# Mamba stages: residual in DRAM, paired products over eight buffers, 16 of 64 units weighed by GpSimd

## The edit

The residual is kept in DRAM and only two chunks of it are in SBUF: each chunk is stored once scaled, and loaded again ahead of its output. The products with B are made two units at a time by one GpSimd instruction, into eight buffers. GpSimd weighs 16 of 64 units, in all four blocks, six units behind its products instead of three. The rows of x_proj go into a part of the gate's buffer instead of one of their own, with the waits that this needs.

```diff
-SCANS, TERMS, PRODUCTS = 4, 3, 4
-LENT = [i < 3 * NS and i % 4 == 2 for i in range(UNITS)]
+SCANS, TERMS, PRODUCTS = 4, 8, 4
+LENT = [i % 4 == 2 for i in range(UNITS)]
+LAG = 6
...
-        xd = s.sb("xd", [XD, CH])
+        xd = gate[0:XD, EB - 1, :]
...
+            def store_res(c):
+                sp.wait_ge(res_ready, KD * (c + 1))
+                sp.dma_start(res_d[:, :, at(c)], res[:, c % 2, :, :]).then_inc(res_stored, 16)
+
+            def load_res(g):
+                r, b, c = CHUNKS[g]
+                if g < 2:
+                    sp.wait_ge(res_stored, 16 * NCH)
+                else:
+                    for m in range(KD):
+                        w = tile["out", g - 2, m]
+                        sp.wait_ge(work_free[w % 2], w // 2 + 1)
+                sp.dma_start(res[:, g % 2, :, :], res_d[:, :, at(b * BCH + (BCH - 1 - c if runs[r][3] else c))])\
+                  .then_inc(res_loaded[g % 2], 16)
+
+            store_res(0)
+            store_res(1)
             store_rows(0)
             for n in range(0, NS, 2):
                 spread(0, n)
+            store_res(2)
+            store_res(3)
             for g in range(NC):
+                load_res(g)
...
                         sp.wait_ge(product_ready, own((g + 1) * UNITS - NS + n + 2))
+                        sp.wait_ge(product_lent, lent((g + 1) * UNITS - NS + n + 2))
                         spread(g + 1, n)
...
                     dve.wait_ge(kept, (g + 1) // 2 * (UNITS // 2))
+                    dve.wait_ge(kept_lent, (g + 1) // 2 * sum(LENT) - sum(LENT[UNITS - LAG:]))
+                if CHUNKS[g][2] and i == UNITS - LAG:
                     dve.wait_ge(kept_lent, (g + 1) // 2 * sum(LENT))
...
             def center(c):
                 dve.wait_ge(ln_mean, c + 1)
-                dve.tensor_tensor(res[:, :, at(c)], x[:, :, at(c)], stat(c, 0).unsqueeze(1).to_broadcast([P, KD, CH]),
+                if c >= 2:
+                    dve.wait_ge(res_stored, 16 * (c - 1))
+                dve.tensor_tensor(res[:, c % 2, :, :], x[:, :, at(c)], stat(c, 0).unsqueeze(1).to_broadcast([P, KD, CH]),
                                   ALU.subtract).then_inc(ln_centered, 1)
...
             def add_res(g, m):
-                if m == 0 and g < NCH:
-                    dve.wait_ge(res_ready, KD * (g + 1))
+                if m == 0:
+                    dve.wait_ge(res_loaded[g % 2], 16 * (g // 2 + 1))
...
+                if m == EB - 1:
+                    act.wait_ge(stored, 16 * min(g + 2, NC))
                 act.wait_ge(work_ready[w % 2], w // 2 + 1)
                 act.activation(gate[:, m, :], bank(w), ACT.Copy).then_inc(work_free[w % 2], 1)
...
-                act.activation(xd[:], bank(w)[0:XD], ACT.Copy).then_inc(work_free[w % 2], 1)
+                if g == 0:
+                    act.wait_ge(xn_ready, 2)
+                if g >= 2:
+                    act.wait_ge(y_ready, EB * (g - 1))
+                act.activation(xd, bank(w)[0:XD], ACT.Copy).then_inc(work_free[w % 2], 1)
...
-            def term(g, i):
+            def terms(g, i):
...
-                n = i % NS
+                n, slot = i % NS, unit % TERMS
...
-                    pool.wait_ge(scanned, unit - TERMS + 1)
-                pool.tensor_tensor(dbu[:, unit % TERMS, :], dx[:, g % 2, i // NS, :], bc[:, 2 * n, :], ALU.mult)\
-                    .then_inc(dbu_ready, 1)
+                    pool.wait_ge(scanned, unit - TERMS + 2)
+                pool.tensor_tensor(dbu[:, slot:slot + 2, :], dx[:, g % 2, i // NS, :].unsqueeze(1).to_broadcast([P, 2, CH]),
+                                   bc[:, 2 * n:2 * n + 3:2, :], ALU.mult).then_inc(dbu_ready, 2)
...
-                    if i >= TERMS and LENT[i - TERMS]:
-                        weigh_lent(g * UNITS + i - TERMS)
-                    term(g, i)
+                    if i % 2 == 0:
+                        if (g or i >= LAG) and LENT[(i - LAG) % UNITS]:
+                            weigh_lent(g * UNITS + i - LAG)
+                        terms(g, i)
```

More of the change, by code:

```diff
@@ L281, in mixers @@
                                                           s.sem("rms_rstd_ready"))
-        xn_ready, res_ready = s.sem("xn_ready"), s.sem("res_ready")
+        xn_ready, res_ready, res_stored = s.sem("xn_ready"), s.sem("res_ready"), s.sem("res_stored")
+        res_loaded = [s.sem("res_loaded0"), s.sem("res_loaded1")]
+        res_d = core.nc.dram_tensor(f"{first}_res", (P, KD, T), F32, kind="Internal").ap()
         work_ready = [s.sem("work_ready0"), s.sem("work_ready1")]
@@ L598, in scale_xn @@
                 dve.wait_ge(rms_rstd_ready, c + 1)
-                dve.tensor_tensor(xn[:, :, at(c)], res[:, :, at(c)],
+                dve.tensor_tensor(xn[:, :, at(c)], res[:, c % 2, :, :],
                                   rms_rstd[c % 2].unsqueeze(1).to_broadcast([P, KD, CH]), ALU.mult).then_inc(xn_ready, 1)
             def add_res(g, m):
-                if m == 0 and g < NCH:
-                    dve.wait_ge(res_ready, KD * (g + 1))
+                if m == 0:
+                    dve.wait_ge(res_loaded[g % 2], 16 * (g // 2 + 1))
                 for other in (tile["out", g, 0], tile["out", g, 1]):
@@ L607, in add_res @@
                 w = tile["out", g, m]
-                dve.tensor_tensor(y[g % 2][:, m, :], bank(w), tokens(res, m, g), ALU.add).then_inc(work_free[w % 2], 1)
+                dve.tensor_tensor(y[g % 2][:, m, :], bank(w),
+                                  res[:, g % 2, m, ::-1] if runs[CHUNKS[g][0]][3] else res[:, g % 2, m, :], ALU.add).then_inc(work_free[w % 2], 1)
             def scale_y(g, m):
@@ L661, in square_x @@
                     act.wait_ge(ln_var, c - 1)
-                act.activation(squares[c % 2], res[:, :, at(c)], ACT.Square).then_inc(ln_squared, 1)
+                act.activation(squares[c % 2], res[:, c % 2, :, :], ACT.Square).then_inc(ln_squared, 1)
             def rms_of(c):
@@ L667, in rms_of @@
                     act.wait_ge(xn_ready, c - 1)
+                if c == 3:
+                    act.wait_ge(stored, 16)
                 act.activation(rms_rstd[c % 2], stat(c, 1), ACT.Ln, bias=consts["eps"][:, 1:2], scale=1.0 + EPS)\
@@ L845, in scale_res @@
                 for k in range(KD):
-                    pool.tensor_tensor(res[:, k, at(c)], res[:, k, at(c)], ln_rstd[c % 2], ALU.mult).then_inc(res_ready, 1)
+                    pool.tensor_tensor(res[:, c % 2, k, :], res[:, c % 2, k, :], ln_rstd[c % 2], ALU.mult).then_inc(res_ready, 1)
             def begin_pad(g):
@@ L938, in _ @@
                         scale_in(CHUNKS[g][0], 1, (i - 11) // 2)
+            for i in range(UNITS - LAG, UNITS):
+                if LENT[i]:
+                    weigh_lent((NC - 1) * UNITS + i)
             for e in range(EB):
@@ L2527, in program @@
             with core.scope() as s:
-                res = s.sb("res", [P, KD, T])
+                res = s.sb("res", [P, 2, KD, CH])
                 xn = s.sb("xn", [P, KD, T])
```

## What the kernel has to compute

```python
def one_direction(x, norm_w, mixer_params, normf):        # layer 0; x is already layer-normed
    residual = x
    hidden = mamba(rmsnorm(residual, norm_w), *mixer_params)
    return rmsnorm(hidden + residual, normf)
# mamba: conv and silu give x_t, a softplus gives dt_t, x_proj gives the rows B_t and C_t
dA = jnp.exp(dt_t[..., None] * A)
h = dA * h + (dt_t * x_t)[..., None] * B_t[:, None, :]
y = jnp.einsum('ben,bn->be', h, C_t)
# y + x * D, times silu(z), then the output projection
```

## The kernel as it stood

| | |
|---|---|
| median of 3 runs | 2972.33 us |
| the profiled execution: its time, its span | 2969.15 us, 2967.0 us |
| busy share of the span: TensorE, VectorE, ScalarE, GpSimd | 83%, 64%, 45%, 51% |
| first Mamba stage | from about 4 us, first scan at 66.1 us, last near 1015 us |
| VectorE's idle time before scans, 60 to 1010 us: decay of ScalarE, product of GpSimd | 21.2 us, 10.6 us |
| GpSimd's copy of one column to `state` (L905) | 222 ns |
| DMA of the B and C rows (`s_bc<-fwd_rows`), 1024 KB | 4.7 us to landing |

### Its profile

The page is one execution under the profiler, slowest core; times in us unless marked ns, Lnnn a source line. Parts: engine busy times, 40 slices in busy tenths (PEclk is TensorE's granted clock), DMA queues, the critical chain, the costliest instruction groups (busy, mean ns, idle before and its releaser), DMA issues. The chain is left out here.

```text
span 2967.0 us, 26152 instructions
## 1 busy us (share of the span) xinstructions
PE 2473.0 (83%) x8044; PEld 1105.3 (37%) x8044; DVE 1911.9 (64%) x2565; ACT 1321.1 (45%) x2058; POOL 1527.2 (51%) x1344
## 2 busy tenths in 40 slices
PE   7888989889887787768888629999779899778978
PEld 3333333323332232323333418888533333223322
DVE  2999999999999733766663320000239999994334
ACT  4656556565564443215555202222045565543333
POOL 2999999999999621300000140000429999993010
PEclk9999999999999999869999769999779999999989
DMA  4031230320312000253220234444330311200000
GB/s 184 1 114 63 77 115 4 118 105 18 114 37 78 0 21 4 93 69 44 35 32 2 85 126 165 185 181 171 101 146 10 114 60 56 114 1 20 0 8 29
DMA packets 72193, 215.13 MB, mean 73 GB/s; under 512 B 14043, under 2 KB 39270, under 8 KB 53494
## 3 DMA queue, kind: packets, MB, share of 16 engines
q1 hardware_dynamic: 65380, 180.85, 18.6%
q10 hardware_dynamic: 3602, 24.22, 2.4%
q0 software_dynamic: 3072, 8.39, 0.8%
HBM read 187.80 MB, written 25.43 MB: 72 GB/s over the span
## 5 line engine op out<-in xcount | busy, mean ns | idle before, releaser
L895 POOL TENSOR_TENSOR s_dbu<-s_dx,s_bc 128x512 f32<-128x512 f32 x768 | 970.5, 1292 | 47.3 <-DVE s_psum L561 43.9
L480 PE MATMUL s_psum<-s_hc,ident 128*128 128x512 f32 x1536 | 832.8, 632 | 180.8 <-DVE s_hc L581 169.2
L764 ACT ACTIVATE s_psum<-s_dt,s_a_neg 128x512 f32<-128x512 f32 x768 | 521.6, 688 | 589.7 <-DVE s_hc L581 588.7
L480 PEld LDWEIGHTS s_psum<-s_hc,ident 128*128 128x128 f32 x1536 | 257.9, 192 | 695.5 <-DVE s_hc L581 507.3
L581 DVE TENSOR_TENSOR s_hc<-s_psum,s_bc 128x512 f32<-128x512 f32 x624 | 419.8, 673 | 0.4 <-issue 0.4
L561 DVE TENSOR_TENSOR_SCAN s_psum<-s_psum,s_state,s_dbu 128x512 f32<-128x512 f32 x312 | 395.1, 1277 | 18.6 <-ACT s_psum L764 12.7
L561 DVE TENSOR_TENSOR_SCAN s_psum<-s_psum,s_dbu 128x512 f32<-128x512 f32 x312 | 381.3, 1222 | 22.0 <-ACT s_psum L764 13.6
L1814 ACT ACTIVATE s_probs<-s_banks 128x512 f32<-128x512 f32 (+3 forms) x384 | 169.6, 492 | 204.5 <-PE s_banks L1637 162.2
L163 POOL TENSOR_TENSOR s_pair<-s_res 128x512 f32<-128x512 f32 x8 | 10.1, 1268 | 413.0 <-issue 402.5
L2205 POOL DMA_INDIRECT s_rows_in<-moe_out_rows,s_place x32 | 30.4, 951 | 358.6 <-DMA moe_out_rows<-s_ys 349.1
L2184 ACT ACTIVATE s_hidden<-s_banks,s_w 128x256 f32<-128x256 f32 x184 | 77.2, 471 | 302.1 <-PE s_banks L2007 302.1
(11 more groups left out here) (295 smaller groups left out, 3340.5 us busy)
## 6 DMA issues: line engine op xcount, KB each, us to landing
s_bc<-fwd_rows SPq DMA_DIRECT2D x64, 1024.0 KB, 4.7
s_bc<-m_rows SPq DMA_DIRECT2D x32, 1024.0 KB, 4.8
s_w<-in_moe_w SPq DMA_DIRECT2D x23, 1028.0 KB, 7.1
s_w<-in_moe_w ACTq DMA_DIRECT2D x23, 1024.0 KB, 5.4
qk_parts<-s_parts SPq DMA_DIRECT2D x48, 128.0 KB, 1.9
s_stack_q<-qk_parts SPq DMA_DIRECT2D x48, 128.0 KB, 4.9
s_stack_k<-qk_parts SPq DMA_DIRECT2D x48, 128.0 KB, 7.8
moe_in_rows<-s_zero SPq DMA_DIRECT2D x1, 5888.0 KB, 18.9
```

What stands on the lines that cost most here:

```text
L480: pe.matmul(psum[:, SCANS + block_no % 2, :], consts["ident"][:], hc[:, unit % PRODUCTS, :], start=(n == 0), stop=(n == NS - 1)).then_inc( ...
L764: act.activation(psum[:, unit % SCANS, :], dt[:, g % 2, i // NS, :], ACT.Exp, scale=a_neg[CHUNKS[g][0]][:, i:i + 1]).then_inc(decay_ready, 1)
L895: pool.tensor_tensor(dbu[:, unit % TERMS, :], dx[:, g % 2, i // NS, :], bc[:, 2 * n, :], ALU.mult)\
```

## Measured

The edit cost 2.1% of the run time.

The changed kernel takes 3035.61 us (median of 4 runs, 3033.35 to 3037.65) against 2972.23 us: the ratio is 1.0213, interval 1.0195 to 1.0231. It is slower by 63 us; 2962 us was predicted.

A forecast was written before the change was run, and what follows sets the result against it. GpSimd, at 110.8 to 113.7 us a chunk, was to become the limit in the Mamba loops. From 2972 us, the loops save 40 and the two fronts lose 30: 2962 us, range 2925 to 3005.

The forecast's parts named there:

- Fronts lose 30 us: At the start of the two Mamba stages, waits for residual stores were to lose 30 us over both stages.
- centering chunk 2 waits for chunk 0's store: First front: squaring moves from 20.5 to near 31.5 us, with ScalarE's first pad copies behind it: 11 us lost.
- chunk 3 likewise: Front: centering chunk 3 waits for a store after the scaling that begins at 45.3 us, about 4 us more lost.
- A pair saves the fixed cost of one instruction, 0.11 to 0.2 us: GpSimd's products with B: 64 of 1.292 us become 32 pairs, saving 3.5 to 6.4 us a chunk.
- GpSimd busy 110.8 to 113.7 us a chunk and so the limit, VectorE 111.1: Mamba loops: lending takes 2.7 us a chunk from VectorE, leaving 111.1; GpSimd at 110.8 to 113.7 becomes the limit.
- Eight buffers should halve the five idle us a chunk of VectorE: Mamba loops: VectorE's five idle us a chunk halve, giving a chunk of about 115.5 us, 3.3 us saved.
- the 40 us that the loops were to win: Mamba loops of both stages: 3.3 us saved a chunk, 40 us over twelve chunks.
- The sum: Whole kernel, from busy times per chunk and the fronts: 2972 - 40 + 30 = 2962 us.
- The prediction's way to the other side: GpSimd's pair costs fully twice a product: over 117 us a chunk, about 3005 us in all; slower overall had 0.34.

## Afterwards

### Why the prediction was wrong

The forecast was 2962 us, faster by 10; the kernel takes 3035.6, slower by 63.

**The main cause is two costs of like size.** Keeping the residual in DRAM lengthens the fronts of the two Mamba stages: done alone in the kernel before it cost 30.6 us. Letting GpSimd weigh units of the last block too lengthens the loops: with the four lent units of that block given back to VectorE the changed kernel took 2997.7 us instead of 3035.6, 38 us less. What is left of the change, pairs over eight buffers with the lag of six, wins about 4 us, which is near the spread of the runs (2997.7 with 12 lent against 3001.9 for the residual alone).

**Fronts lose 30 us: right.** The argument was that centering chunk 2 waits for chunk 0's store and ScalarE does the first pad copies behind it, and chunk 3 likewise. A store of 512 KB took a median of 3.1 us, where some 4 were estimated. The squaring came at 30.46 us instead of 20.54 (31.5 was forecast), the first scan 17.6 us later, and between the stages, where the second front lies, 12.7 us were lost: 30.3 together.

**A pair saves the fixed cost of one instruction, 0.11 to 0.2 us: right in kind, a little low.** 2.362 us against 2 x 1.292 saves 0.22 us. With each pair split in two the kernel took 26 us more.

**GpSimd busy 110.8 to 113.7 us a chunk and so the limit, VectorE 111.1: right for GpSimd's size, 2 low for VectorE.** They measured 891.84 / 8 = 111.5 and 904.07 / 8 = 113.0 us, so VectorE stayed the busier. Over the eight chunks it did lose 32 weighings of 0.673 us, but its 16 scalings of y took 29.8 us in all instead of 19.3; with the pairs split they took 19.4.

**"Eight buffers should halve the five idle us a chunk of VectorE": this step failed.** The idle time grew from 4.8 to 8.5 us a chunk, and a chunk took 121.9 us (975.3 / 8) instead of 115.5. With it failed the 40 us that the loops were to win: they lost 35. The step took the products for the only thing of GpSimd's that others wait for. The buffers did what they were for: VectorE's waits for products, 10.6 us of the first stage before, are gone. But a weighing that is lent has no such slack: `hs` is one buffer, and TensorE adds the units in order. In the last block GpSimd also makes the next chunk's steps, and just behind it the gating, and its queue is in order. One weighing, followed in the trace, stood behind two products of those steps and a pair of 2.35 us, and TensorE stood 3.06 us for it. TensorE waited 110.3 us of the first stage for GpSimd's weighings (6.4 before), in gaps up to 4.1 us; 53.7 of them lie behind weighings of the last block, and with that block given back 42.9 us were left in all. Behind the gap of 3.06 us its granted clock was 0.57 of full speed over 8 us, and two matmuls took 1.9 to 2.1 us instead of 1.02.

From there it reaches the others. ScalarE copies TensorE's projections in the same queue as the decays, and waited 80.6 us for them in the first stage (4.0 before; 17.6 with the last block given back). VectorE waited 32.9 us for decays (21.2 before), and 20.8 us for GpSimd to free `hs` (none before).

**Amount was the wrong measure.** The sum compared busy times per chunk. With 12 units lent as before the change, but four of them in the last block and none in the one ahead of it, GpSimd has the same work, and the kernel took 3030.9 us instead of 2997.7. The place of the lent work costs 33 us; its amount, 16 instead of 12, about 5, which is near the spread of the runs.

**The lag of six units is a part of it, not a cause by itself.** With 16 lent, four units behind instead of six took 15.6 us off (TensorE's wait 110.3 to 51.2 us); with 12 lent, none in the last block, only 4.3.

What was not separated: which of GpSimd's own 14 instructions in the last block and just behind it costs how much, as none of them was moved. GpSimd also stands waiting for ScalarE's logarithm near there, 28.3 us in the first stage; that is not what the last block's weighings add, for with them given back it stood 28.6 us, and the loops took 5.4 us less than in the kernel before. The kernels with units given back or with four units behind also let the first products of a chunk wait until all four blocks of its steps are made. Their traces show no pair waiting for that, but it was not run alone. A second `hs` buffer was not tried either, nor a front in which the store is not waited for.

The prediction's way to the other side, a pair that costs twice a single product, gave about 3005 us and was not what happened; the range ended there.

### What to carry to other kernels

When work is lent to a helper engine, ask of each piece where it will stand in that engine's queue and who waits for it in order, rather than adding it to a busy time per pass: 12 weighings a chunk cost 33 us more when four of them lay in the block where the helper has other work. More buffers took away the waits for the products that they hold and no others, so look for the operand that has one buffer. And a store that frees a buffer in a stage's front can lie on the front's path: two waits for a store of 512 KB cost 15 us a stage here, with nothing lost in the loops.

### What the runs showed of the hardware

GpSimd's `tensor_tensor` in fp32 cost mostly by the column here and little by the instruction: medians of 1267 ns for 512 columns and 2356 ns for 1024 make 1089 ns for 512 columns and 178 ns beside them. The Trainium skill, GPSIMD Engine Reference, section 3.1, gives about 2.6 cycles an element for two inputs; at the 1.2 GHz that it names, an estimate of 1109 ns for 512 columns, and the runs agree within 2%.

VectorE's scaling of y, whose two tensors both lie in SBUF, grew with GpSimd's instructions. Durations in ns (least, median, longest), kernel before and then the changed one:

```profile
L612 DVE SCALAR_TENSOR_TENSOR s_dx<-s_dx,norms x16: 719/920/1789, 269.6 to 1041.1; 128x512 f32<-128x512 f32 x16
```

```profile
L641 DVE SCALAR_TENSOR_TENSOR s_dx<-s_dx,norms x16: 746/1432/2868, 290.9 to 1081.3; 128x512 f32<-128x512 f32 x16
```

The longest, 2.87 us from 414.84 us on, began while a pair ran from 414.81 for 2.35 us, and ended 0.55 us after it. VectorE's weighings, which read one tensor from PSUM, stayed as they were (673 and 672 ns). The Trainium skill, SBUF — State Buffer, section "SBUF: two separate sides", calls the port pair that the two engines share an exclusive lock, held for a whole instruction; these times agree. Here it is a small cost: the 16 instructions took 29.8 us instead of 19.3, 10.5 more, and splitting the pairs brought them back to 19.4 us (median 1074 ns) while the kernel took 26 us longer.
